# Loads of ids, image rows and categories for two tiles at a time

## The edit

Ids, row numbers, image rows and categories are loaded for both tiles of a loop turn by one DMA each. Ids and row numbers of the next turn are loaded at the start of SyncE's second tile (j = 1). Image rows and categories are loaded in the first tile (j = 0), for this tile and the next, behind its item rows, where before each tile's came at the end of the tile before. Each kind of load has one semaphore in place of two, and row_no and cates_sb have their slot axis moved inward. The core of the diff:

```diff
-            def load_ids(row, j):
-                sp.dma_start(ids_raw[:, j, :], ids[bass.ds(row, P), :]).then_inc(ids_loaded[j], 16)
-
-            def load_mm(row, j):
-                sp.dma_start(mm_sb[:, j, :], item_mm[bass.ds(row, P), :]).then_inc(mm_loaded[j], 16)
-
-            def load_cates(row, j):
-                sp.dma_start(cates_sb[:, j, :, :],
-                             cates[:, bass.ds(row, P)].partition_broadcast(CATES)).then_inc(cates_loaded[j], 16)
-
-            def load_row_no(row, j):
-                sp.dma_start(row_no[0:1, j, :, :], ids[bass.ds(row, P), 0:L + 1:L].rearrange("p c -> c p").unsqueeze(0),
-                             allow_slow_non_contiguous=True).then_inc(row_no_loaded[j], 16)
+            def load_ids(row):
+                sp.dma_start(ids_raw[:], ids[bass.ds(row, SLOTS * P), :].rearrange("(j p) l -> p j l", p=P)
+                             ).then_inc(ids_loaded, 16)
+
+            def load_row_no(row):
+                sp.dma_start(row_no[:].rearrange("o c j p -> o c (j p)"),
+                             ids[bass.ds(row, SLOTS * P), 0:L + 1:L].rearrange("r c -> c r").unsqueeze(0),
+                             allow_slow_non_contiguous=True).then_inc(row_no_loaded, 16)
+
+            def load_mm(row):
+                sp.dma_start(mm_sb[:], item_mm[bass.ds(row, SLOTS * P), :].rearrange("(j p) d -> p j d", p=P)
+                             ).then_inc(mm_loaded, 16)
+
+            def load_cates(row):
+                sp.dma_start(cates_sb[:].rearrange("c k j p -> c k (j p)"),
+                             cates[:, bass.ds(row, SLOTS * P)].partition_broadcast(CATES)).then_inc(cates_loaded, 16)
 
...
             def tile(i, j, first, last):
 
-                n = value(sp, SLOTS * i + j + 1)
-                row = value(sp, (SLOTS * (i + 1) + j) * P)
-                sp.wait_ge(ids_ready, n)
+                sp.wait_ge(ids_ready, value(sp, SLOTS * i + j + 1))
                 sp.sem_inc(loads_begun, 1)
-                if not last:
-                    load_ids(row, j)
-                    load_row_no(row, j)
+                if j == SLOTS - 1 and not last:
+                    row = value(sp, SLOTS * (i + 1) * P)
+                    load_ids(row)
+                    load_row_no(row)
                 load_item_rows(j)
+                if j == 0 and not opening(i):
+                    taken, row = value(sp, SLOTS * i), value(sp, SLOTS * i * P)
+                    sp.wait_ge(mmT_ready, taken)
+                    sp.sem_inc(loads_begun, 1)
+                    load_mm(row)
+                    sp.wait_ge(onehot_ready, taken)
+                    sp.sem_inc(loads_begun, 1)
+                    load_cates(row)
                 if not opening(i):
                     load_col_rows(j)
                 sp.sem_inc(sp_off_taken, 1)
-                if not first and not (last and j == SLOTS - 1):
-                    before, after = value(sp, SLOTS * i + j), value(sp, (SLOTS * i + j + 1) * P)
-                    sp.wait_ge(mmT_ready, before)
-                    sp.sem_inc(loads_begun, 1)
-                    load_mm(after, 1 - j)
-                    sp.wait_ge(onehot_ready, before)
-                    sp.sem_inc(loads_begun, 1)
-                    load_cates(after, 1 - j)
-
-            for j in range(SLOTS):
-                load_ids(j * P, j)
-                load_row_no(j * P, j)
-            for j in range(SLOTS):
-                load_mm(j * P, j)
-                load_cates(j * P, j)
+
+            load_ids(0)
+            load_row_no(0)
+            load_mm(0)
+            load_cates(0)
 
...
-                dve.wait_ge(ids_loaded[j], count_loaded)
+                dve.wait_ge(ids_loaded, count_loaded)
...
-                dve.wait_ge(row_no_loaded[j], count_loaded)
+                dve.wait_ge(row_no_loaded, count_loaded)
...
-                pe.wait_ge(mm_loaded[j], value(pe, 16 * (i + 1)))
+                pe.wait_ge(mm_loaded, value(pe, 16 * (i + 1)))
```

More of the change, by code:

```diff
@@ L86, in build_rec_head @@
         ids_use = sb("ids_use", [P, SLOTS, L], int32)
-        row_no = sb("row_no", [1, SLOTS, 2, P], int32)
+        row_no = sb("row_no", [1, 2, SLOTS, P], int32)
         row_off = sb("row_off", [1, SLOTS, 2, P], int32)
@@ L93, in build_rec_head @@
         mm_sb = sb("mm_sb", [P, SLOTS, D])
-        cates_sb = sb("cates_sb", [CATES, SLOTS, 2, P], int32)
+        cates_sb = sb("cates_sb", [CATES, 2, SLOTS, P], int32)
         rows = sb("rows", [P, SLOTS, L + 1, D])
@@ L152, in build_rec_head @@
         ps_sc = ps_hp[:, REAL * D:REAL * D + REAL * SC]
[L155 to L158, removed]
+        ids_loaded = sem("ids_loaded")
+        mm_loaded = sem("mm_loaded")
+        cates_loaded = sem("cates_loaded")
+        row_no_loaded = sem("row_no_loaded")
         item_rows_landed = [[sem(f"item_rows_landed{j}_{q}") for q in range(P // BATCH)] for j in range(SLOTS)]
@@ L550, in make_ids @@
                     dve.wait_ge(act_off_taken, act_taken)
-                nc.vector.tensor_scalar(row_off[0:1, j, 0, :], row_no[0:1, j, 0, :], float(4 * D), None, ALU.mult)
-                nc.vector.tensor_scalar(col_pad[:], row_no[0:1, j, 1, :], 0.0, float(ZERO_ROW * 4 * D), ALU.is_equal,
+                nc.vector.tensor_scalar(row_off[0:1, j, 0, :], row_no[0:1, 0, j, :], float(4 * D), None, ALU.mult)
+                nc.vector.tensor_scalar(col_pad[:], row_no[0:1, 1, j, :], 0.0, float(ZERO_ROW * 4 * D), ALU.is_equal,
                                         ALU.mult).then_inc(col_pad_known, 1)
@@ L559, in make_ids @@
                 dve.wait_ge(col_pad_known, n)
-                nc.vector.scalar_tensor_tensor(row_off[0:1, j, 1, :], row_no[0:1, j, 1, :], float(4 * D), col_pad[:],
+                nc.vector.scalar_tensor_tensor(row_off[0:1, j, 1, :], row_no[0:1, 1, j, :], float(4 * D), col_pad[:],
                                                ALU.mult, ALU.add)
@@ L613, in early @@
                 nc.vector.bn_stats(ln_stats[:], ps_y).then_inc(stats_ready, 1)
-                dve.wait_ge(cates_loaded[j], loaded)
+                dve.wait_ge(cates_loaded, loaded)
                 dve.wait_ge(stats_ready, n)
-                nc.vector.tensor_scalar(onehot[:], cates_sb[:, j, :, :], cate_no[:, 0:1], None, ALU.is_equal
+                nc.vector.tensor_scalar(onehot[:], cates_sb[:, :, j, :], cate_no[:, 0:1], None, ALU.is_equal
                                         ).then_inc(onehot_ready, 1)
```

## The program it belongs to

```python
like_feat = cate_emb[likes]
view_feat = cate_emb[views]
id_feat = item_emb[item_id]
y = item_mm @ mm_w + mm_b
...
img_feat = jax.nn.gelu(y, approximate=False)
seq_emb = jnp.where(mask[..., None], 0.0, item_emb[item_seq])
hist_feat = seq_emb.sum(1) / cnt
x = jnp.stack([user_feat, like_feat, view_feat, id_feat, img_feat, hist_feat], axis=1)
...
out = jax.nn.sigmoid(h2 @ mlp_w3 + mlp_b3)
```

## Where the time went without the edit

| what | value |
|---|---|
| time, median of 3 runs | 7983.44 us (7982.09 to 7987.1) |
| the profiled execution | 7979.51 us, span 7977.2 us |
| GpSimd busy | 5936.5 us (74%), 6281 instructions |
| TensorE busy | 4886.4 us (61%) |
| VectorE busy | 4736.1 us (59%) |
| ScalarE busy | 1705.7 us (21%) |
| chain that ended last, by engine | SyncE's sequencer 76%, issue 20%, GpSimd 3% |
| chain, by line | L336 (item rows) 50%, L327 (addresses into registers) 15%, L344 (16 rows of the last column) 6%, L314, L304, L307 and L310 (the four loads) 1% each |

### One profiled run, no edit

How to read it: one execution, slowest core, us unless ns; L and a number is a source line. 1 busy time by engine, 2 the same in 40 slices (tenths; PEclk the granted TensorE clock), 3 DMA queues, 4 the chain that set the end, 5 groups by cost and what they waited for, 6 DMA issues and landing times.

```text
span 7977.2 us, 116127 instructions
## 1 busy us (share of the span) xinstructions
PE 4886.4 (61%) x14593; PEld 2689.2 (34%) x14593; DVE 4736.1 (59%) x5654; ACT 1705.7 (21%) x2819; POOL 5936.5 (74%) x6281
## 2 busy tenths in 40 slices
PE   3556566666666666656666666666666665656666
PEld 2333333333333333333333333333333333333333
DVE  4665566556655565565655566565655666555655
ACT  1222222222222222222222222222222222222222
POOL 7777777777777777777777777777777777777774
PEclk9777777777777777777777777777777777777777
DMA  3222222222222222222222222222222222222221
GB/s 93 57 57 57 57 57 57 57 58 57 57 57 57 58 57 57 57 57 57 57 57 57 58 57 57 57 57 57 57 56 56 57 56 56 57 56 57 56 56 33
DMA packets 347761, 456.71 MB, mean 57 GB/s; under 512 B 189324, under 2 KB 243479, under 8 KB 346935
## 3 DMA queue, kind: packets, MB, share of 16 engines
q0 software_dynamic: 200768, 411.57, 20.8%
q1 hardware_dynamic: 111056, 22.89, 1.6%
q10 hardware_dynamic: 35110, 15.44, 0.8%
HBM read 449.28 MB, written 0.07 MB: 56 GB/s over the span
## 4 chain that ended last, share of the span: by engine, by line
SPq 76%; issue 20%; POOL 3%; PE 1%; DVE 0%; ACT 0%; DMA 0%; ACTq 0%; DVEq 0%; POOLq 0%
SPq L336 50%; SPq L327 15%; SPq L344 6%; POOL rows L390 3%; SPq L314 1%; SPq L304 1%; SPq L307 1%; SPq L310 1%; PE ps_h L796 0%; SPq L255 0%; DVE mix L685 0%; DVE ps_gs L692 0%; DVE hist_sum L651 0%; DMA row_no<-in_ids 0%; DMA rows<-in_item_emb,ids_use 0%
## 5 line engine op out<-in xcount | busy, mean ns | idle before, releaser
L390 POOL DMA_INDIRECT rows<-in_item_emb,ids_use x6274 | 5935.7, 946 | 1953.6 <-issue 1906.0
L796 PE MATMUL ps_h<-w_sb,pairT 128*128 128x512 f32 x3840 | 2042.9, 676 | 7.2
L631 DVE TENSOR_REDUCE rows<-rows 128x128 f32<-128x5376 f32 x128 | 1171.0, 9148 | 239.6 <-DMA rows<-in_item_emb,ids_use 234.6
L796 PEld LDWEIGHTS ps_h<-w_sb,pairT 128*128 128x128 f32 x3840 | 785.9, 219 | 964.6 <-issue 851.5
L796 PE MATMUL ps_h<-w_sb,gT 128*128 128x512 f32 x1536 | 1021.8, 803 | 113.7 <-ACT gT L520 113.7
L692 DVE TENSOR_REDUCE ps_gs<-mix 128x768 f32<-128x4608 f32 x128 | 1028.0, 8031 | 4.4
L755 PE MATMUL ps_hp<-gnn_sb,xT 128*128 128x128 f32 x1280 | 491.4, 487 | 413.2 <-ACT xT L497 342.3
L833 PE MATMUL ps_gs<-ident,g 128*128 128x128 f32 x768 | 197.0, 429 | 702.6 <-DVE g L704 702.6
L785 PE MATMUL ps_x<-ident,mix 128*128 128x128 f32 x128 | 54.3, 424 | 838.2 <-DMA mix<-in_item_emb 772.6
L685 DVE TENSOR_TENSOR mix<-att,ps_hp 128x3840 f32<-128x3840 f32 x128 | 531.6, 4153 | 4.4
L796 PEld LDWEIGHTS ps_h<-w_sb,gT 128*128 128x128 f32 x1536 | 357.9, 257 | 490.1 <-issue 325.1
(11 more groups left out here) (109 smaller groups left out, 5217.8 us busy)
## 6 DMA issues: line engine op xcount, KB each, us to landing
mix<-in_item_emb SPq DMA_DIRECT2D x16384, 0.5 KB
rows<-in_item_emb ACTq DMA_DIRECT2D x14112, 0.5 KB
rows<-in_item_emb,ids_use POOLq DMA_INDIRECT x6274
rows<-in_item_emb SPq DMA_DIRECT2D x2016, 0.5 KB
mm_sb<-in_item_mm SPq DMA_DIRECT2D x128, 64.0 KB
w_sb<-in_mlp_w ACTq DMA_DIRECT2D x1, 5376.0 KB, 28.7
ids_raw<-in_ids SPq DMA_DIRECT2D x128, 25.5 KB
row_no<-in_ids SPq DMA_DIRECT2D x128, 1.0 KB
```

What stands on the lines that cost most here:

```text
L390: return nc.gpsimd.indirect_dma_start(out=dst, out_offset=None, in_=item_emb, in_offset=bass.IndirectOffsetOnAxis(ap=ids_use[:, j, column: ...
L631: nc.vector.tensor_reduce(rows[:, j, L, :], rows[:, j, 0:FIRST_ROWS, :].rearrange("p l d -> p d l"), AX.X, ALU.add).then_inc(rows_a_summed, 1)
L796: return nc.tensor.matmul(ps_h1[:], lhsT, w1_sb[:, k, :], start=False, stop=stop)
```

## Timing with the edit

Change in run time: -0.69%.

The changed kernel takes 7928.94 us (median of 6 runs, 7926.88 to 7931.49) against 7984.07 us for the kernel before in the same comparison: ratio 0.9931, 95% interval 0.9918 to 0.9944, so 0.7% faster. The profiled execution took 7927.99 us, with a span of 7925.7 us.

The account below looks back on a forecast made before the run. SyncE's issue time bounds the kernel before, GpSimd's gathers the one after: last gather at about 7852 us, plus 3 for landing and sums, 58 tail and 6 from span to measured time, about 7919; predicted 7918 us, range 7898 to 7950.

Parts of the forecast that it names:

- SyncE was the limit before: SyncE's sequencer in the loop before: issues without a stop, 124.0 us per two tiles, against 122.4 for GpSimd's 98 gathers.
- What SyncE saves: SyncE's loads, waits, counters and addresses: 3.15 us saved per two tiles, 2.3 net, leaving 121.7 us.
- The growth: Issue time of SyncE's four doubled loads: if the part above 0.23 us grows with size, about 0.8 us added.
- a net 1.0 us would do: SyncE per two tiles: a net saving of only 1.0 us would already reach about 7919 us.
- GpSimd sets the new end: End of the kernel: SyncE could finish 147 us earlier, at 7772, so GpSimd's last gather, at about 7852, becomes the limit.
- 3 + 58 = 61 us: After GpSimd's last gather begins: landing and the last sums add 3 us, the tail 58.
- without its 31 stalls: GpSimd's gathers: 47.6 - 31 x 0.3 = 38 us of stalls vanish, moving the last gather's start from 7889.9 to about 7852.
- The term from span to measured time: End of the sum: the difference between profiled span and measured time, taken as 6 us.
- Image rows behind the item rows cost nothing: Even tiles' image rows load behind their own 128 item rows: no cost while SyncE runs ahead of GpSimd.
- The feared way to slower: SyncE's doubled single-element loads add 4 us, not 0.8: two tiles grow 0.85 us, about 8038 us; slower given 0.09.

## Afterwards

### Why the prediction was right

The main cause of the measured gain: SyncE's issue time set the pace before, 124.0 us for two tiles; the merged loads cut SyncE's own need to 120.5 us, and GpSimd's gathers, 98 x 1.25 = 122.5 us for two tiles, stop the gain there. It was shown from both sides. With one of GpSimd's 49 gathers per tile left out, the kernel before stayed at 7976.18 us (ratio 0.9997, interval 0.9988 to 1.0007), while the changed kernel fell to 7774.14 us (0.9743, against 0.9931 for the change alone).

- **SyncE was the limit before: right.** Leaving out its image and category loads, with nothing merged or moved, gave 7921.81 us (ratio 0.9923, interval 0.9906 to 0.9939, against 0.9918 to 0.9944 for the change). The Trainium skill names this case in "Perfetto Trace Analysis", section "What "DMA-bound" means": a kernel can be bound by the issuing sequencer, whose track is then solid DMA slices. The trace agrees: SyncE had no wait inside the loop before, and has 97 after, 135.7 us in all. The section also says that large descriptors are what matter then. Here the number of DMA instructions did, while the rows of ids and images kept their size: splitting the four merged loads into eight, in the same places, cost SyncE 3.0 us per two tiles (123.43 against 120.46) and gave 7952.07 us.
- **What SyncE saves: the mechanism right, the size too small.** Forecast were 2.3 us net per two tiles: 3.15 saved, 0.8 lost because doubled loads would take longer in proportion. Measured are 124.0 - 120.46 = 3.5, with SyncE's own need read where GpSimd had one gather less per tile. The growth was the mis-sized term: the four doubled loads take 0.40 + 0.73 + 0.41 + 0.31 = 1.85 us against 0.36 + 0.71 + 0.36 + 0.32 = 1.75 for one tile's, so 0.1 us and not 0.8. It did not touch the time, because even the smaller saving was more than GpSimd allowed to be used; the prediction had said that a net 1.0 us would do.
- **GpSimd sets the new end: right.** Forecast was that the end no longer hangs on SyncE's last row but on GpSimd's last gather, with 3 + 58 = 61 us behind its start. SyncE's last row ended at 7919.3 us in the old trace, 57.9 us before the end; GpSimd's last gather began at 7864.8 in the new one, 60.9 us before the end. That is 54.5 - 3.0 = 51.5 us off the span. It is less than 64 x (124.0 - 122.5) = 96 us, in part because SyncE's first two tiles, which have no single rows of the last column, took it only 112.7 us in the old trace (8.39 to 121.06).
- **The time, 7918 forecast and 7929 measured.** The last gather was placed at 7852 us and began at 7864.8. Of these 13 us, 5.0 are the step "without its 31 stalls": one of the 31 was the 5.3 us wait ahead of the first gather, which no change of the loop takes away. 2.4 more came because the first gather began at 9.3 us instead of 6.9, and 6.1 because the 6274 gathers were busy 5941.8 us instead of 5935.7; whether that belongs to the change or to the one profiled execution is not shown. The gaps between the gathers came out 0.6 us shorter. The term from span to measured time, taken as 6 us, was 3.
- **Image rows behind the item rows cost nothing: right.** TensorE's transposes of the image rows show no wait for a DMA, 83.7 us of plain issue in 128 instructions against 84.6 before.
- **The feared way to slower did not come.** Doubled loads of single elements were to cost far more than twice; the row-number load went from 0.71 to 0.73 us.

### What to carry to other kernels

When a queue that only issues DMAs never waits, suspect its issue time as the limit, even if it counts as no busy engine: sum its instructions over the run and compare with the next slowest engine's sum, since the difference is all that any saving there can bring (here 54.5 us). Then take work from that next engine, as was done here with one gather per tile: where the time does not move, the queue is the limit. Merge small loads into fewer instructions where, as here, an instruction's issue time hardly grows with its rows (0.36 to 0.40 us for twice the ids). Once such a queue waits, as SyncE does for 135.7 us here, stop relieving it: what counts is the next engine, here 1.25 us per gather.

### What the runs showed of the hardware that had not been expected

- Issue time on SyncE hardly depends on size in this range: 0.36 us for a load of 128 rows of ids and 0.40 for 256; 0.71 us for 256 single numbers and 0.73 for 512.
- Loading addresses into registers costs by where a group begins in the row of 128 addresses, and not only by their number. From places that are multiples of 16, ScalarE loaded 10 in 1.28 us, 16 in 1.31, 22 in 2.00 and 32 in 2.14 to 2.26 (medians). From other places, ScalarE took 7.0 us for 32 (from 74 and from 86), and SyncE 4.74 for 22 (from 106) and 2.34 for 10 (from 118): about 0.22 us per address. SyncE's 16 from place 112 took 1.23. So with SyncE's single rows raised from 16 to 22, the six more cost 5.6 us per tile, of which the rows themselves are 1.9. Which multiple a place has to be was not tried.
- GpSimd's gathers, 0.944 us long in the profile, repeat every 1.25 us even when nothing holds them up, so the spacing is the price. The Trainium skill says the same in "Perfetto Trace Analysis", section "GPSIMD Engine Instruction": time them by the spacing of their starts and not by the reported duration. The trace agrees: 98 x 1.25 = 122.5 us is what two tiles of the changed kernel take, and 98 x 0.944 = 92.5 is not.
